# A four-layer graph network: layer 0 gathers normalized rows and projects their sums, and the neighbour lists are put in order by one-hot products

## What was changed

Layer 0's table now holds h itself: ScalarE normalizes x in place, and the rows are stored. The neighbours' h is gathered and summed. The sum is transposed and divided by the degree by one product with a diagonal matrix, and only then projected. The node's own x is gathered in sorted order and normalized once more with a mean and scale that travel with the lists; it is transposed and projected into the same PSUM bank. `XV` and `LIST` in DRAM are gone. The lists are ordered by 26 products of a one-hot matrix of places with the lists spread over the tiles, accumulated in one PSUM bank. GpSimd computes the score weights `WE` that VectorE computed before, and weights of later layers are loaded and kept at other moments.

```diff
-        own_work = [(1.95, ("own", t, part)) for t in range(NT) for part in range(2)]
-        work = first + own_work[:8] + second + own_work[8:]
+    PERM = sorted([((i + 1) * 1.2, 0, i, t) for i, t in enumerate(range(N_POOL))]
+                  + [((i + 1) * 0.6, 1, i, t) for i, t in enumerate(range(N_POOL, NT))])
...
# TensorE
-        def own(t, part):
...
-                last = e.matmul(p_own[t % 2][0:n, :], ht_of(t, t)[:, k, 0:n], W0[0][:, k, :], start=k == 0, stop=k == 3)
...
+        def own_tr(s):
...
+            for k in range(4):
+                last = e.transpose(p_ho[:, k * P:k * P + n], HO[s % 2][0:n, k * P:(k + 1) * P], ident[0:n, 0:n])
+        def own_mm(s):
...
+            for k in range(4):
+                e.matmul(p_own[s % 2][0:n, :], HTO[:, k, 0:n], W0[1][:, k, :], start=k == 0, stop=False)
+            e.matmul(p_own[s % 2][0:n, :], ones16[0:3, 0:n], B3[0:3, :], start=False, stop=False).then_inc(S["own_mm"], 1)
+        def agg_tr(s):
...
+            for k in range(4):
+                last = e.matmul(p_ag[:, k * P:(k + 1) * P], GB[:, BASE[0, s], k * P:(k + 1) * P], DG[s % 2], start=True, stop=True)
+        def agg_mm(s):
...
+            for k in range(4):
+                last = e.matmul(p_own[s % 2][0:n, :], HTA[:, k, 0:n], W0[0][:, k, :], start=False, stop=k == 3)
...
-        for s in range(NT):
-            own_self(s)
+        e.wait_ge(S["qhot"], 1)
+        for n, (_, by, i, t) in enumerate(PERM):
+            e.wait_ge(S[("m_pool", "m_vector")[by]], i + 1)
+            e.matmul(p_list, QHOT[:, t, :], MHOT[by][i % 6], start=n == 0, stop=n == NT - 1).then_inc(S["listed"], 1)
...
-        for s in range(NT):
-            for k in range(4):
-                products(0, s, k)
...
+        for r in range(-1, NT + 1):
+            if r in range(NT):
+                agg_tr(r)
+            if r + 1 < NT:
+                own_tr(r + 1)
+            if r in range(NT):
+                agg_mm(r)
+            if r + 1 < NT:
+                own_mm(r + 1)
+            if r - 1 in range(NT):
+                node_tr(ORDER[r - 1], r - 1)
+                for k in range(4):
+                    products(0, r - 1, k)
...
# ScalarE, layer 0
+        own_h(0)
+        for r in range(-1, NT + 1):
+            if r in range(NT):
+                agg_ht(r)
+            if r + 1 < NT:
+                own_ht(r + 1)
+            if r + 2 < NT:
+                own_h(r + 2)
+            if r - 1 in range(NT):
+                new_h(0, r - 1)
+                node_ht(ORDER[r - 1], r - 1)
+                products_out(0, r - 1)
...
# GpSimd
-            e.indirect_dma_start(dr["LIST"], bass.IndirectOffsetOnAxis(ap=ADDR[:, t:t + 1], axis=0), R[:, t, :], None,
+            e.tensor_tensor(MHOT[0][i % 6].rearrange("p (s c) -> p s c", c=LCOL), OHS[:, t, :].unsqueeze(2).broadcast_to([P, NT, LCOL]),
+                            R[:, t, 0:LCOL].unsqueeze(1).broadcast_to([P, NT, LCOL]), ALU.mult).then_inc(S["m_pool"], 1)
...
-                e.indirect_dma_start(XV[s % NX], None, dr["XV"], bass.IndirectOffsetOnAxis(ap=NID[:, ORDER[s]:ORDER[s] + 1], axis=0),
+            e.indirect_dma_start(X[:, t, :], None, dr["x"], bass.IndirectOffsetOnAxis(ap=NID[:, t:t + 1], axis=0),
...
# VectorE
-                place(e.tensor_tensor(PA, (S2, PB, S1)[l - 1], AB[n].unsqueeze(1).broadcast_to([P, 4, D]), ALU.mult))
-                e.tensor_reduce(WE[:, l - 1, :, 8 - 8 * s:8 - 8 * s + NH], PA.rearrange("p k (h o) -> p k h o", h=NH), AX.X,
+        e.tensor_tensor(QHOT, IOTA.unsqueeze(1).broadcast_to([P, NT, P]), PLACE.unsqueeze(2).broadcast_to([P, NT, P]),
+                        ALU.is_equal).then_inc(S["qhot"], 1)
...
+            e.tensor_tensor(MHOT[1][i % 6].rearrange("p (s c) -> p s c", c=LCOL), OHS[:, t, :].unsqueeze(2).broadcast_to([P, NT, LCOL]),
+                            R[:, t, 0:LCOL].unsqueeze(1).broadcast_to([P, NT, LCOL]), ALU.mult).then_inc(S["m_vector"], 1)
...
-            own(e.scalar_tensor_tensor(X[:, t, :], X[:, t, :], RDEG[:, t:t + 1], xv[:, 0:D], ALU.mult, ALU.add))
-            e.scalar_tensor_tensor(X[:, t, :], X[:, t, :], 0.0, xv[:, D:2 * D], ALU.max, ALU.add).then_inc(S["x_new"], 1)
+            e.scalar_tensor_tensor(X[0:n, t, :], p_own[s % 2][0:n, :], 0.0, X[0:n, t, :], ALU.max, ALU.add).then_inc(S["x_new"], 1)
```

More of the change, by code:

```diff
@@ L395, in edges @@
     small = [take(20) for _ in range(2)]
[L396 to L399, removed]
     ring = at[0]
@@ L409, in edges @@
     ADJ = [take(NSEG * SEG)]
-    TO = [WO[0][:, 0:D], WO[1][:, 0:D], take(D), take(D)]
+    AB = [S2[:, k, :] for k in range(4)] + [take(D) for _ in range(2)]
     PARTS = [v[0:1, 0:HALF].bitcast(BF16) for v in (KIND, AHEAD, take(HALF))]
@@ L458, in edges @@
             at_set, s = at_set + 1, s + c
-    XV_AFTER = [next(r for r in range(max(s, FIRST_XV), NT) if r == NT - 1
-                     or NT * (FIRST[r + 1] - FIRST[FIRST_XV]) >= (s - 2) * (TOTAL - FIRST[FIRST_XV])) for s in range(NT)]
     STEP_OF_LAST = ORDER.index(NT - 1)
     SETUP = dict(ident=2, xpad=3, mark=9, eight=10, start=11, id=13, upper=15, mrow=20, ones=21, we=22, ones16=23, classes=24, line=25,
-                 sm=26, cap=26 + len(set(SLOTS)))
+                 sm=26, iota=27, cap=27 + len(set(SLOTS)))
     def bank(kind, which, k):
@@ L486, in wait_used @@
         n = FIRST[s] + k + 1
-        if l == 0:
+        if l == 0 and k == 0:
+            e.wait_ge(S["moved"], s + 1)
+            e.wait_ge(S["agg_tr"], s + 1)
+        elif l == 0:
             e.wait_ge(S["added"], adds_ahead(s + 1))
@@ L494, in adds_ahead @@
     def adds_ahead(s):
-        return sum(max(len(halvings(SLOTS[t])), 1) for t in ORDER[:s])
+        return sum(len(halvings(SLOTS[t])) for t in ORDER[:s])
     def wait_num_read(e, l, s):
@@ L579, in sync @@
                 load_x((t + 3) // 4)
[L581 to L593, removed]
+            if t == 6:
+                for h in range(8):
+                    a, o = divmod(64 * h, HALF)
+                    e.dma_start(WL[0][:, :, a, o:o + 64], dr["W1"][h].rearrange("(k p) o -> p k o", p=P)).then_inc(S["w1"], 16)
+            if t == 11:
+                e.wait_ge(S["bank_out"], bank("mix", 1, 3) + 1)
+                e.wait_ge(S["bias_sum"], 1)
+                for n in range(6):
+                    l, s = divmod(n, 2)
+                    l, NH = l + 1, HEADS[l + 1]
+                    F = D // NH
+                    if l < 3:
+                        src = dr[f"a{l}"][:, s * F:(s + 1) * F].rearrange("(q h) o -> q h o", q=1)
+                    else:
+                        src = dr[f"a3{s}"].rearrange("(q h o) -> q h o", q=1, h=1)
+                    e.dma_start(AB[n].rearrange("p (h o) -> p h o", h=NH), src.broadcast_to([P, NH, F])).then_inc(S["ab"], 16)
+            for i in (i for i in range(NT) if min(H_STEP[i] + 3, NT) == t):
+                store_h(i)
         e.wait_ge(S["ranked"], 1)
@@ L597, in sync @@
                         RANK8[0:n, t0:t1, :]).then_inc(S["places"], 16)
[L598 to L601, removed]
+        e.wait_ge(S["bank_out"], bank("mix", 1, 3) + 1)
+        e.dma_start(dr["PW"][0], WA[:, 0:4 * D]).then_inc(S["pw0"], 16)
+        e.dma_start(dr["PW"][1], WB).then_inc(S["pw1"], 16)
+        e.wait_ge(S["w1"], 8 * 16)
+        for a in range(2):
+            e.dma_start(dr["PW"][2].rearrange("p (k a o) -> p k a o", k=4, a=2)[:, :, a, :], WL[0][:, :, a, 0:HALF]).then_inc(S["pw2"], 16)
         for l in range(4):
             if l == 1:
-                wait_products(e, 2 * NT - 1)
-                e.wait_ge(S["mean"], 1)
+                e.wait_ge(S["own"], NT)
+                e.wait_ge(S["pw0"], 16)
+                e.wait_ge(S["pw3"], 16)
+                src = dr["PW"][3].rearrange("p (k a o) -> p k a o", k=4, a=2)
+                for a in range(2):
+                    e.dma_start(WL[1][:, :, a, 0:HALF], src[:, :, a, :]).then_inc(S["wl1"], 16)
+                e.wait_ge(S["pw1"], 16)
                 e.wait_ge(S["pw4"], 16)
-                e.dma_start(WLF[0][:, 0:4 * D], dr["PW"][4]).then_inc(S["w_end"], 16)
+                e.dma_start(WB, dr["PW"][4]).then_inc(S["w_end"], 16)
             for s, t in enumerate(ORDER if l < 3 else []):
@@ L674, in node_tr @@
             e.wait_ge(S["h"], m + 1)
-            turn_rows((HH[m % 2] if m < NT else H) if src is None else src, rows(t), m)
-        def own(t, part):
[L679 to L688, removed]
-                last = e.matmul(p_own[t % 2][0:n, :], ht_of(t, t)[:, k, 0:n], W0[0][:, k, :], start=k == 0, stop=k == 3)
[L690 to L698, removed]
+            turn_rows(H if src is None else src, rows(t), m)
+        def own_tr(s):
+            n = rows(ORDER[s])
+            e.wait_ge(S["own_h"], s + 1)
+            if s:
+                e.wait_ge(S["own_ht"], s)
+            for k in range(4):
+                last = e.transpose(p_ho[:, k * P:k * P + n], HO[s % 2][0:n, k * P:(k + 1) * P], ident[0:n, 0:n])
+            last.then_inc(S["own_tr"], 1)
```

(196 more changed lines are left out.)

296 lines of the change are left out of this document (121 added, 175 removed).

## The computation

```python
h = maximum(layernorm(x), 0)
mask = adj > 0
agg = mask @ h / maximum(mask.sum(1), 1)
combined = concatenate([h @ W_self + b_self, agg @ W_nb + b_nb], -1)
x = x + relu(combined @ W_comb + b_comb)
```

## Baseline

| | value |
|---|---|
| time, median of 3 runs | 1117.89 us |
| span of the profiled execution | 1245.1 us |
| PE (TensorE) busy | 880.5 us (71%) |
| DVE (VectorE) busy | 777.1 us (62%) |
| POOL (GpSimd) busy | 634.6 us (51%) |
| ACT (ScalarE) busy | 427.0 us (34%) |
| mean granted TensorE clock | 0.868 |
| HBM read, written | 209.81 MB, 53.66 MB |

### Its profile

The page is one execution under the profiler, slowest core; times in us unless marked ns, Lnnn a source line. Parts: engine busy times, 40 slices in busy tenths (PEclk is TensorE's granted clock), DMA queues, the critical chain, the costliest instruction groups (busy, mean ns, idle before and its releaser), DMA issues. The chain is left out here.

```text
span 1245.1 us, 11275 instructions
## 1 busy us (share of the span) xinstructions
PE 880.5 (71%) x2786; PEld 486.0 (39%) x2786; DVE 777.1 (62%) x2327; ACT 427.0 (34%) x1277; POOL 634.6 (51%) x636
## 2 busy tenths in 40 slices
PE   1989789983733666875599989527889935756665
PEld 0344344331223555652366545314544422322322
DVE  4999968533135466924379988237998823545774
ACT  3678773100112233431244434225664430100100
POOL 4007014767157374517466660465667136766772
PEclk9989989995867798997799999867998956887967
DMA  9999989487268485727477760475778246665661
GB/s 366 402 388 332 409 298 304 119 260 208 96 213 266 142 236 188 234 80 223 140 209 212 200 198 35 123 212 164 206 215 220 89 114 179 192 184 164 194 187 71
DMA packets 87599, 257.49 MB, mean 207 GB/s; under 512 B 18694, under 2 KB 22182, under 8 KB 83433
## 3 DMA queue, kind: packets, MB, share of 16 engines
q0 software_dynamic: 46896, 157.18, 44.2%
q1 hardware_dynamic: 33116, 85.89, 18.7%
q10 hardware_dynamic: 7516, 13.63, 3.1%
HBM read 209.81 MB, written 53.66 MB: 212 GB/s over the span
## 5 line engine op out<-in xcount | busy, mean ns | idle before, releaser
L1143 POOL DMA_INDIRECT arena<-T,arena x476 | 498.0, 1046 | 330.5 <-issue 129.3
L747 PE MATMUL psum<-arena 128*128 128x264 f32 (+1 forms) x832 | 220.8, 412 | 79.0 <-ACT arena L866 48.3
L771 PE MATMUL psum<-arena,misc 128*128 128x512 f32 x408 | 211.6, 640 | 49.5 <-issue 25.7
L747 PEld LDWEIGHTS psum<-arena 128*128 128x128 f32 (+1 forms) x832 | 164.4, 202 | 150.3 <-ACT arena L866 63.2
L1522 DVE TENSOR_TENSOR arena<-arena 128x512 f32<-128x512 f32 x238 | 157.5, 689 | 5.6 <-remote 2.6
L819 PE MATMUL psum<-arena 128*128 128x512 f32 (+1 forms) x208 | 119.8, 729 | 54.9 <-ACT arena L863 29.9
L670 PE MATMUL psum<-misc,arena 128*128 128x128 f32 (+1 forms) x520 | 85.2, 289 | 90.3 <-ACT arena L850 46.5
L709 PE MATMUL psum<-arena 128*128 128x512 f32 (+1 forms) x208 | 102.4, 638 | 31.5 <-ACT arena L897 18.4
L771 PEld LDWEIGHTS psum<-arena,misc 128*128 128x128 f32 x408 | 76.6, 203 | 121.5 <-issue 91.0
L670 PEld LDWEIGHTS psum<-misc,arena 128*128 128x128 f32 (+1 forms) x520 | 65.2, 148 | 131.6 <-ACT arena L850 56.8
L1309 DVE FIND_INDEX8 arena<-arena 128x8 uint32<-128x674 f16 x130 | 108.9, 855 | 0.0
(11 more groups left out here) (143 smaller groups left out, 986.0 us busy)
## 6 DMA issues: line engine op xcount, KB each, us to landing
arena<-in_adj SPq DMA_DIRECT2D x25, 1663.5 KB, 11.9
T<-arena SPq DMA_DIRECT2D x75, 260.0 KB
arena<-T,arena POOLq DMA_INDIRECT x476
T<-arena ACTq DMA_DIRECT2D x25, 256.0 KB, 10.5
XV<-in_x SPq DMA_DIRECT2D x1, 6400.0 KB
XV<-arena ACTq DMA_DIRECT2D x25, 256.0 KB
PW<-arena POOLq DMA_DIRECT2D x5, 1024.0 KB, 27.4
arena<-in_x SPq DMA_DIRECT2D x1, 3072.0 KB, 18.6
```

The source lines that it names most:

```text
L747: last = e.matmul(p_wh[0:n, a, :], ht[:, k, 0:n], WL[l][:, k, a, :], start=k == 0, stop=k == 3)
L771: e.matmul(p_num[s % 3].rearrange("p (a o) -> p a o", a=2), ident, halves(GB[:, BASE[l, s] + of[n][0], :])[:, :, 0:HALF], start=n == 0, st ...
L1143: e.indirect_dma_start(GB[:, BASE[l, s] + k, 0:ROW], None, dr["T"][l], bass.IndirectOffsetOnAxis(ap=(IDP if l else IDX)[:, t, k:k + 1], ax ...
```

## Measured

The edit cost 14.3% of the run time.

The changed kernel took 1278.78 us (1276.87 to 1282.55, four runs), the kernel before 1118.93 us beside it: 1.143 times as long, with a 95% interval of 1.141 to 1.146, 160 us slower. The direction was forecast, the size was not: 1190 us, with a range up to 1220.

A forecast was written before the change was run, and what follows sets the result against it. TensorE was to bound layer 0, about 400 us from the first gather against 303, starting layer 1 at 620 us instead of 555; these 65 us and 10 for the profile's excess made 75 us slower: 1190 us, range 1155 to 1220.

The forecast's parts named there:

- TensorE becomes the limit, at 15 us a tile: Layer 0: 14.0 us of TensorE work a tile plus 1 us of waits on ScalarE's copies, against GpSimd's 190 us in all.
- The old stage: Kernel before, layer 0's first gather to layer 1's: taken as 303 us, some 10 us of it absent in timed runs.
- the stall that the forecast counted as a gain: Layer 0 of the kernel before: GpSimd's 35.6 us wait for the stores of the own rows, said to be gone.
- The search would end 8 us earlier: End of the search: about 8 us earlier, with ScalarE relieved of the first projections; part of 30 us gained.
- The lists 22 us behind the search in place of 46: Search to layer 0's first gather: some 22 us in place of 46, as the list's way through DRAM goes.
- forecast +75: Whole kernel: layer 1 starts 65 us later, plus 10 us for the profile's excess over timed runs: 75 us slower.
- the new stage: Changed kernel, layer 0's first gather to layer 1's: about 400 us, from 365 of TensorE, 26 of waits, a tail of 12.
- layers 1 to 3: The layers behind layer 0: forecast to stay the same.
- The way to a faster kernel that the forecast named: Layer 0: uninterrupted products near 10 us a tile let earlier lists and lost stall win; about 1085 us, chance of faster 0.06.

The follow-up runs named there:

- the second trace: The kernel before, unchanged, run again for a trace as short as the timed runs: it took 1121.5 us and the trace spans 1119.4 us.

## Looking back

### Why the prediction was right on the direction and wrong on the size

**The main cause: 193 us of projections on TensorE now stand behind the lists.** The changed kernel took 1278.8 us and the kernel before 1118.9. Layer 0, from its first gather to layer 1's, went from 238 to 384 us, 146 of the 155 us between the two traces. In the old kernel the neighbour projection ran during the search (54 to 204 us), and the own one from 204 to 306 us, nearly half of it before the first gather at 251.5 us and the rest beside the first gathers. In the new one both can only run once the lists are there: they take 97 and 96 us of TensorE in layer 0. TensorE is busy there for 353 of the 384 us (178 of 238 before), one tile every 13.9 us. VectorE stands 221 us for it, while GpSimd would need only about 7.2 us a tile for its gathers (144 us busy and 145 gaps of 0.3). With the own projection's matmuls left out the kernel took 1215.2 us; with the same number of matmuls put into the search instead, where TensorE stood idle for 117 us, 1212.6. So for the own projection it is the place of the work, not its amount, that costs. With three quarters of the neighbour projection gone too it took 1155.3 us; no run put those matmuls back under the search. With GpSimd's share of the search gone as well (28.6 us, below) it took 1124.1.

**TensorE becomes the limit, at 15 us a tile: right, and 1 us too long.** The forecast added the old kernel's group times (3.7 + 3.9 + 4.2 + 1.3 + 0.9 = 14.0 us) and 1 us of waits. The trace has 13.90 us from round to round, of which 0.71 us are waits: the waits were nearly right, and the work is 13.2 us. The uninterrupted products are shorter than the group means (own 3.60 in place of 3.9, layer 1's 3.83 in place of 4.2), which more than makes up for the bias product that had no term (0.39) and the diagonal one (1.05 in place of 0.9). The stage came out at 384 us, not 400.

**The old stage was too long by 65 us: the first error.** The forecast took 303 us for the old layer 0 from a trace that spans 1245 us, knew that timed runs are 127 us shorter, and credited only 10 us of that to this stage. A trace of an execution as short as the timed ones has 238 us there. That adds 65 - 10 = 55 us to the loss. The sum knew the discrepancy and spread it by guess; the rule that was open to it was to take the stage's share of the span, 303/1245 x 127 = 31 us, and to widen the range by as much. Even that would have been half of it. The long trace held a 35.6 us wait of GpSimd for the stores of the own rows that the short one does not have, and 35.3 us of waits, ahead of the gathers of the own rows, for the VectorE instruction that frees their buffers (L1421), where the short one has 4.1: together 66.8 us of GpSimd's idle time, as much as the stage was too long. So the stall that the forecast counted as a gain was not in the timed executions. Why that one execution was longer stays open.

**The search would end 8 us earlier: the second error, 33 us.** It ended at 230.6 us in place of 205.7. The change moves the fold of the score weights from VectorE to GpSimd, and the forecast had no term for it. In the kernel before, VectorE ran the fold from 205.6 to 233.6 us, behind the search, and then still stood 15.7 us for the lists; in the changed kernel GpSimd runs it from 124 to 190 us, inside the search that VectorE bounds. There VectorE's two-operand instructions of 40 elements wait for the running GpSimd instruction: 0.20 us becomes 3.14 and 2.40 us, and two such instructions in each of six tiles make the two groups 28.7 us longer. Without the fold the kernel took 1250.2 us, 28.6 less, and the search ended at 200.5 us: 5 of the 8 us that were forecast are there, but that they come from ScalarE's relief is not shown. The Trainium skill has this on the page SBUF — State Buffer, section SBUF: two separate sides: an instruction of VectorE with two SBUF inputs and a GpSimd instruction that reads SBUF lock the same pair of ports, and the later one stands until the other's whole instruction is done. The trace agrees: the held VectorE instruction ends at 149.71 us, within 0.1 us of the GpSimd one (149.65), and those with one input keep their 0.20 and 0.85 us.

**The lists 22 us behind the search in place of 46: right in sign, 10 us short.** It took 31.7 us. The forecast had no row for the 26 products; they are one accumulation on TensorE, start 6 us behind the search, when VectorE has made the one-hot matrix (4.4 us), and take 24.4 us one behind another, at a granted clock of 0.82 over the stage, behind a long idle stretch. The 14 us gained in this stage (45.8 to 31.7), and the 5 us by which the search ended earlier without the fold, are what the change gains.

Put together, in us: forecast +75; the old stage 55 more, the new stage 16 less, the search 33, the lists 10, layers 1 to 3 -1: +156, against 155 between the spans. The step that failed most is the length of the old stage; without the fold, the second error, the kernel took 1250.2 us and was still 60 us above the forecast. The way to a faster kernel that the forecast named, products near 10 us a tile, did not happen: a tile took 13.9 us. With the own projection left out a tile took 10.5 us, and even that kernel took 1215.2 us, 96 more than the kernel before.

**Where the gain of lighter rounds ends.** With the own projection out, the usual round took 10.5 us, yet 63.5 us were saved and not 26 x 3.5 = 91. The largest piece, 12 us, is missing in the last five rounds: ahead of the tile with 15 gathers GpSimd waited 30.9 us for a slot in the ring of gather buffers, and TensorE then stood 9.1 us before that tile's sums. It was read from one trace and no run changed the ring, so it is a reading and not a test.

### What to carry to other kernels

Before moving work behind a dependence, ask which stage it leaves and what bounds that stage: the own projection's matmuls, which under a search bound by VectorE moved the time by less than 3 us, cost 63.5 us behind it, two thirds of their 96 us on TensorE. Work given to GpSimd is not off VectorE's path when both run two-operand instructions at the same time; for each such pair count a wait of up to the length of the GpSimd instruction, however short VectorE's is, and ask whether the work was on VectorE's path where it stood before. And when a trace spans 10% more than the timed runs, get a second one or carry the whole discrepancy into the range: here a share by length would have found 31 of the 65 us.

### What the runs showed of the hardware beyond the forecast

- A VectorE instruction with two tensor inputs of 40 elements took up to 3.81 us beside GpSimd's tensor_tensor, in place of 0.20; instructions with one input (FIND_INDEX8 0.85 us, MAX8 0.20) were not touched.
- The kernel before shows the conflict the other way round. Six of the 26 stores of the lists, which GpSimd issues, took 1.89 to 3.07 us in place of 0.98, each beside a product of the fold on VectorE and each ending 0.84 to 0.86 us behind it; beside VectorE's tensor_reduce (L1350, one input) none was longer. Together that is 11 us of the 46 between search and first gather. Both engines' timelines in the second trace:

```profile
205.63 2.28 DVE L1348 TENSOR_TENSOR arena<-arena 128x2048 f32<-128x2048 f32 x1
206.17 2.59 POOL L1131 DMA_INDIRECT LIST<-arena  x1 [0.30 <-issue]
209.06 0.98 POOL L1131 DMA_INDIRECT LIST<-arena  x1 [0.30 <-issue]
```

  No run moved the fold alone, so what it cost there is an estimate from these rows.
- GpSimd's tensor_tensor of 128x2048 fp32 took 4.51 us, VectorE's in the kernel before 2.28.
- TensorE's granted clock read 0.50 (1.2 of 2.4 GHz) over the 117 us in which it had nothing to do, up to 220 us. The first own projection of layer 0, after that and after the list products, took 5.75 us, the next one 3.60. Filling part of the idle time with matmuls gave 1.00 and 0.97 in the 80 us of them and moved the time by less than 3 us; TensorE stood idle again behind them and read 0.50 from 200 to 232 us, so this run does not price the clock of layer 0.
- Two executions of the kernel before differed by 126 us with the same work: busy times within 3% on every engine (TensorE 880 and 857 us, VectorE 777 and 775), nearly all of it in gaps.
